# Wide cross attention: scores by three one-pass products of split queries and keys

### What does this kernel compute?

```python
def _L1_xattn_ref(inputs_q, inputs_kv, Wq, bq, Wk, bk, Wv, bv, Wo, bo):
    q = jnp.einsum('bsd,dhe->bshe', inputs_q, Wq) + bq
    k = jnp.einsum('bsd,dhe->bshe', inputs_kv, Wk) + bk
    v = jnp.einsum('bsd,dhe->bshe', inputs_kv, Wv) + bv
    q = q / jnp.sqrt(jnp.asarray(HD, dtype=q.dtype))
    scores = jnp.einsum('bqhd,bkhd->bhqk', q, k)
    weights = jax.nn.softmax(scores, axis=-1)
    ctx = jnp.einsum('bhqk,bkhd->bqhd', weights, v)
    out = jnp.einsum('bqhd,hde->bqe', ctx, Wo) + bo
    return out
...
x = x + _L1_xattn_ref(_layernorm(x, axis=-1), ctx_1024, ctx_1024, L1_xattn_Wq, ...)
```

### Which lines change?

Queries and keys are each split in two: a part rounded to the type float32r (`qhi`, `chi`), and the difference between the full value and it (`qlo`, `clo`), in the same type. A score is now qhi*chi + qhi*clo + qlo*chi, three matmuls that accumulate in the same bank, each over 402 columns; the product qlo*clo is left out. ScalarE writes `qhi` where it wrote `qT`, VectorE makes `qlo` from the same PSUM bank, and GpSimd makes `chi` and `clo` once for each batch, for the next batch during heads 2 and 3 of this one, and for the first batch at the start of the stage.

```diff
...
 from concourse import mybir
 
 F32 = mybir.dt.float32
+F32R = mybir.dt.float32r
 BF16 = mybir.dt.bfloat16
 I32 = mybir.dt.int32
 ALU = mybir.AluOpType
...
         s = Stage(nc, ctx, g.sems, name + "_heads")
         kv = [s.sb(f"context{i}", [P, KT, P]) for i in range(2)]
         a_head = s.sb("a_head", [P, P + 1])
-        qT = [s.sb(f"qT{i}", [P, 2 * P]) for i in range(2)]
+        qhi = [s.sb(f"qhi{i}", [P, 2 * P], F32R) for i in range(2)]
+        qlo = [s.sb(f"qlo{i}", [P, 2 * P], F32R) for i in range(2)]
+        chi = [s.sb(f"chi{i}", [P, KEYS + 1], F32R) for i in range(2)]
+        clo = [s.sb(f"clo{i}", [P, KEYS + 1], F32R) for i in range(2)]
         probs = [s.sb(f"probs{i}", [P, KEYS]) for i in range(2)]
         pT = [s.sb(f"pT{i}", [P, KT, 2 * P]) for i in range(2)]
         mixed = s.sb("mixed", [P, 2 * P])
...
         inverse = s.sb("inverse", [P, 2, 2])
         kv_loaded = [s.sem(f"kv_loaded{i}") for i in range(2)]
         a_copied, q_product, q_ready = s.sem("a_copied"), s.sem("q_product"), s.sem("q_ready")
+        qlo_ready, pad_cleared = s.sem("qlo_ready"), s.sem("pad_cleared")
+        chi_ready, clo_ready = s.sem("chi_ready"), s.sem("clo_ready")
         scores_ready, parts_ready, peak_ready = s.sem("scores_ready"), s.sem("parts_ready"), s.sem("peak_ready")
         shift_ready, exp_done = s.sem("shift_ready"), s.sem("exp_done")
         transposed = [s.sem(f"transposed{i}") for i in range(2)]
...
         cbf = cb[:, :, :].rearrange("p t h -> p (t h)")
         LAST = BATCHES * HEADS - 1
         QUARTER = KEYS // 4
+        WIDE = QUARTER + 2
 
         EARLY = KT // 2
         block = ctx.enter_context(nc.Block())
...
         def _(pool):
             def take(b, h):
                 pool.wait_ge(q_ready, b * HEADS + h)
+                pool.wait_ge(qlo_ready, b * HEADS + h)
                 pool.tensor_copy(a_head[:, :], A[:, :, :].rearrange("p h c -> p (h c)")[
                     :, bass.ds(h * (P + 1), P + 1)]).then_inc(a_copied, 1)
 
-
+            def split_high(b, slot):
+
+                wait(pool, scores_ready, (b - 1) * (4 * HEADS))
+                pool.tensor_copy(chi[slot][:, 0:KEYS], g.ctxT[:, b, :]).then_inc(chi_ready, 1)
+
+            def split_low(b, slot):
+
+                pool.wait_ge(chi_ready, b + 1)
+                pool.tensor_tensor(clo[slot][:, 0:KEYS], g.ctxT[:, b, :], chi[slot][:, 0:KEYS], ALU.subtract)\
+                    .then_inc(clo_ready, 1)
+
+            def batch(b, slot):
+                for h in range(HEADS):
+                    if b or h:
+                        take(b, h)
+                    if h == 2 and b + 1 < BATCHES:
+                        split_high(b + 1, 1 - slot)
+                    if h == 3 and b + 1 < BATCHES:
+                        split_low(b + 1, 1 - slot)
+
+            for i in range(2):
+                for t in (chi[i], clo[i]):
+                    pool.memset(t[:, KEYS:KEYS + 1].bitcast(F32), 0.0).then_inc(pad_cleared, 1)
+            split_high(0, 0)
+            split_low(0, 0)
             pool.tensor_copy(a_head[:, :], A[:, 0, :]).then_inc(a_copied, 1)
-            with pool.Fori(1, HEADS) as h:
-                take(0, h)
-            with pool.Fori(1, BATCHES) as b:
-                with pool.Fori(0, HEADS) as h:
-                    take(b, h)
+            for b in range(BATCHES):
+                batch(b, b % 2)
 
         @block.tensor
         def _(pe):
...
                 pe.matmul(q_ps, a_head[:, 0:P], hT[:, bass.ds(b * (2 * P), 2 * P)], start=True, stop=True)\
                     .then_inc(q_product, 1)
 
-            def scores(n, b, k, q):
+            def scores(n, slot, k, q):
+
 
 
                 u = n * 2 + q
+                rows = slice(q * P, (q + 1) * P)
+
+                def keys(part, bank):
+                    return part[slot][:, bank * QUARTER:bank * QUARTER + WIDE]
+
                 pe.wait_ge(q_ready, n + 1)
-                for i, (bank, width) in enumerate(((3, QUARTER + 1), (2, QUARTER + 1), (0, QUARTER), (1, QUARTER))):
-
+                for i, pair in enumerate(((3, 2), (0, 1))):
+                    for bank in pair:
+                        if bank == 3:
+                            wait(pe, exp_done, u * 2 - 1)
+                        if bank == 2:
+                            wait(pe, exp_done, u * 2)
+                        pe.matmul(score[:, bank, 0:WIDE], qhi[k][:, rows], keys(chi, bank), start=True, stop=False)
+                        pe.matmul(score[:, bank, 0:WIDE], qhi[k][:, rows], keys(clo, bank), start=False, stop=False)
                     if i == 0:
-                        wait(pe, exp_done, u * 2 - 1)
-                    if i == 1:
-                        wait(pe, exp_done, u * 2)
-                    ins = pe.matmul(score[:, bank, 0:width], qT[k][:, q * P:(q + 1) * P],
-                                    g.ctxT[:, b, bank * QUARTER:bank * QUARTER + width], start=True, stop=True)
-                    if i % 2 == 1:
-                        ins.then_inc(scores_ready, 1)
+                        pe.wait_ge(qlo_ready, n + 1)
+                    for bank in pair:
+                        ins = pe.matmul(score[:, bank, 0:WIDE], qlo[k][:, rows], keys(chi, bank), start=False,
+                                        stop=True)
+                    ins.then_inc(scores_ready, 1)
 
             def transposes(n, q, groups):
                 u = n * 2 + q
...
 
             def step(b, h, k, slot, before):
                 n = b * HEADS + h
+                if isinstance(h, int) and h == 0:
+                    pe.wait_ge(chi_ready, b + 1)
+                    pe.wait_ge(clo_ready, b + 1)
                 if isinstance(h, int) and h == 1:
 
                     pe.wait_ge(kv_loaded[slot], (b - slot) * 16 + 32)
                 project(n, b)
                 if before >= 2:
                     mix_tiles(n - 2, k, slot_of(h, slot, 2), range(EARLY, EARLY + 2))
-                scores(n, b, k, 0)
+                scores(n, slot, k, 0)
                 if before >= 1:
                     transposes(n - 1, 1, (0, 1))
                 if before >= 2:
...
                     mix_tiles(n - 2, k, slot_of(h, slot, 2), range(EARLY + 4, KT))
                 if before >= 1:
                     transposes(n - 1, 1, (3,))
-                scores(n, b, k, 1)
+                scores(n, slot, k, 1)
                 transposes(n, 0, (0, 1))
                 if before >= 1:
                     mix_tiles(n - 1, 1 - k, slot_of(h, slot, 1), range(0, 2))
...
                     mix_tiles(n - 1, 1 - k, slot_of(h, slot, 1), range(2, EARLY))
                 transposes(n, 0, (3,))
 
+            pe.wait_ge(pad_cleared, 4)
             walk(pe, step)
             mix_tiles(LAST - 1, 0, 1, range(EARLY, KT))
             transposes(LAST, 1, range(4))
...
             def step(b, h, k, slot, before):
                 n = b * HEADS + h
                 act.wait_ge(q_product, n + 1)
-                act.activation(qT[k][:, :], q_ps, ACT.Identity, bias=a_head[:, P:P + 1]).then_inc(q_ready, 1)
+                wait(act, qlo_ready, n - 1)
+                act.activation(qhi[k][:, :], q_ps, ACT.Identity, bias=a_head[:, P:P + 1]).then_inc(q_ready, 1)
                 if before >= 1:
                     copy_groups(act, 0, copy, n - 1, 1 - k, 1, (0,))
                 exps(n, k, 0)
...
                                                    scalar=inverse[:, k, q:q + 1], in1=rows, op0=ALU.mult, op1=ALU.add)
                 ins.then_inc(out_added, 1)
 
+            def query_rest(n, k):
+                dve.wait_ge(q_ready, n + 1)
+                dve.scalar_tensor_tensor(out=qlo[k][:, :], in0=q_ps, scalar=a_head[:, P:P + 1], in1=qhi[k][:, :],
+                                         op0=ALU.add, op1=ALU.subtract).then_inc(qlo_ready, 1)
+
             def step(b, h, k, slot, before):
                 n = b * HEADS + h
+                query_rest(n, k)
                 shifts(b, h, n, 0)
                 if before >= 1:
                     inverses(n - 1, 1 - k)
```

### What does the profiler show before the change?

One profiled execution on the slowest core, in us unless ns is written; L12 is line 12 of the kernel. 1 busy time (PEld: TensorE's weight loads), 2 busy tenths in 40 slices (PEclk: granted clock), 3 DMA queues, 4 the chain that ended last, 5 costly groups with the idle time before them and its releaser, 6 DMA issues. The chain is left out here.

```text
span 3754.0 us, 56616 instructions
## 1 busy us (share of the span) xinstructions
PE 3296.0 (88%) x18140; PEld 2124.1 (57%) x18140; DVE 2139.7 (57%) x3815; ACT 1843.3 (49%) x3711; POOL 253.1 (7%) x260
## 2 busy tenths in 40 slices
PE   3359999999278778865999999999999999999996
PEld 2132333333145435534677777777777777777774
DVE  3568888887156656653445555555455455455454
ACT  2225777777156646633344444444444444444442
POOL 0030000000033223300000000000000000000000
PEclk7688999999678988896999999999999999999998
DMA  3052211211400000001000000000000000000000
GB/s 84 20 196 53 53 45 48 51 45 28 39 1 1 6 15 1 0 6 26 18 0 5 5 0 9 0 0 9 0 9 0 0 9 0 9 0 0 0 0 13
DMA packets 148950, 75.51 MB, mean 20 GB/s; under 512 B 101026, under 2 KB 139580, under 8 KB 148860
## 3 DMA queue, kind: packets, MB, share of 16 engines
q1 hardware_dynamic: 148860, 74.36, 7.8%
HBM read 52.77 MB, written 21.17 MB: 20 GB/s over the span
## 5 line engine op out<-in xcount | busy, mean ns | idle before, releaser
L704 PE MATMUL banks<-L_xattn_heads_pT,L_xattn_heads_context 128*128 128x256 f32 (+1 forms) x3328 | 823.2, 379 | 0.0
L678 PE MATMUL banks<-contextT,L_xattn_heads_qT 128*128 (+2 forms) x2048 | 740.4, 504 | 4.5 <-ACT L_xattn_heads_probs L777 2.3
L770 ACT ACTIVATE L_xattn_heads_pT<-banks 128x512 f32<-128x512 f32 x512 | 305.1, 596 | 749.1 <-PE banks L691 749.0
L704 PEld LDWEIGHTS banks<-L_xattn_heads_pT,L_xattn_heads_context 128*128 128x128 f32 (+1 forms) x3328 | 593.2, 190 | 59.6
L1346 DVE TENSOR_REDUCE L_xattn_heads_peaks<-banks 128x1 f32<-128x802 f32 x512 | 502.2, 989 | 78.5 <-PE banks L1216 70.9
L1324 ACT ACTIVATE L_xattn_heads_probsT<-banks 128x512 f32<-128x512 f32 (+1 forms) x832 | 458.0, 595 | 144.0 <-PE banks L1254 142.2
L678 PEld LDWEIGHTS banks<-contextT,L_xattn_heads_qT 128*128 128x128 f32 x2048 | 369.0, 190 | 267.5 <-issue 28.4
L813 DVE TENSOR_REDUCE L_xattn_heads_peak<-banks 128x1 f32<-128x802 f32 x256 | 254.2, 993 | 442.7 <-PE banks L678 442.7
L691 PE MATMUL banks<-ident,L_xattn_heads_probs 128*128 128x128 f32 (+1 forms) x3328 | 488.7, 273 | 2.0 <-ACT L_xattn_heads_pT L770 0.9
L691 PEld LDWEIGHTS banks<-ident,L_xattn_heads_probs 128*128 128x128 f32 (+1 forms) x3328 | 401.9, 140 | 123.0 <-issue 51.2
L764 DVE COPY L_xattn_heads_pT<-banks 128x512 f32<-128x512 f32 (+1 forms) x512 | 250.0, 488 | 299.5 <-PE banks L691 299.5
(11 more groups left out here) (360 smaller groups left out, 3498.5 us busy)
## 6 DMA issues: line engine op xcount, KB each, us to landing
L_xattn_keys<-L_xattn_kv_parts SPq DMA_DIRECT2D x24, 400.2 KB, 3.8
L_xattn_kstack<-L_xattn_keys SPq DMA_DIRECT2D x64, 150.1 KB
L_xattn_values<-L_xattn_kv_values SPq DMA_DIRECT2D x8, 936.0 KB, 4.4
L_xattn_values<-L_xattn_values SPq DMA_DIRECT2D x32, 234.0 KB
L_xattn_kstack<-L_xattn_keys SPq DMA_DIRECT2D x64, 100.1 KB
context_raw<-in_ctx_dram SPq DMA_DIRECT2D x8, 768.0 KB
L_xattn_heads_context<-in_ctx_dram SPq DMA_DIRECT2D x8, 768.0 KB
L_xattn_kstack<-L_xattn_keys SPq DMA_DIRECT2D x64, 50.0 KB
```

Of the source, the lines that this page charges most:

```text
L678: ins = pe.matmul(score[:, bank, 0:width], qT[k][:, q * P:(q + 1) * P], g.ctxT[:, b, bank * QUARTER:bank * QUARTER + width], start=True, s ...
L704: ins = pe.matmul(mix, kv[slot][0:rows, t, :], pT[k][0:rows, t, :], start=(t == 0), stop=(t == KT - 1))
L770: return act.activation(o, i, ACT.Copy)
```

### How fast was the old version?

| what | value |
|---|---|
| three runs, us | 3750.23, 3751.53, 3761.74 |
| median, us | 3751.53 |
| span of the profiled execution, us | 3754.0 |
| TensorE busy | 3296.0 us, 88% of the span |
| VectorE busy | 2139.7 us, 57% |
| ScalarE busy | 1843.3 us, 49% |
| GpSimd busy | 253.1 us, 7% |
| mean granted TensorE clock | 0.930 |

### What was predicted before the run?

TensorE was taken to set the time where the change acts. From 3751.5 us, 154 us saved on 256 score units and 7 us added for the first key split gave 3605 us, between 3565 and 3650.

### What happened to the run time?

Change in run time: -2.7%.

The changed kernel takes 3652.69 us, the median of four runs (3646.89 to 3663.54), against 3751.29 us before, the median of four too. The ratio is 0.9727 with a 95% interval from 0.9709 to 0.9745, so some 102 us are gone. The profiled execution is the slowest of the four, with a time of its own of 3663.54 us and a span of 3661.8 us.

The account below looks back on a forecast made before the run.

Parts of the forecast that it names:

- What the gain comes from: Score matmuls on TensorE, which sets the time: 12 one-pass instructions a unit replace 8 two-pass ones, saving 154 us over 256 units.
- the time of the old score unit: Two score units in each head on TensorE, read as 2.85 and 2.91 us for 8 instructions, taken as 2.88 us.
- The new unit: A changed score unit on TensorE: 12 one-pass instructions over 402 columns, some 0.19 us each, 2.28 us in all.
- the wait of bank 2: Bank 2 of the next unit waits 3.6 us from last score to second exponential's end; little was counted for it.
- chain of 5.5 us: Between two units: 2.28 + 3.60 - 0.38 us, said to just fit the shorter unit distance, shrunk from 6.33 to 5.73 us.
- The remainder of the queries on VectorE: Making the queries' remainder on VectorE was claimed to be hidden behind the first four score matmuls.
- The start of the stage: GpSimd splits the first batch's keys before the stage: two passes of at most 3.7 us, once, about 7 us.
- The way to the other side: Rounded type not one-pass: 0.356 us an instruction, unit 4.27 us, kernel near 4110 us; slower in all given 0.05.

### Why was the prediction right in kind and too large in size?

The forecast was 3605 us, in a range from 3565 to 3650, and 0.93 for faster. The kernel is faster, and lies at the upper end of the range: its median of 3652.69 us is 2.7 us beyond, and the forecast's 3751.5 us times the ratio are 3649. By the medians 98.6 us (102 by the ratio) were gained where 146 were forecast. The direction and the mechanism came true; the size was missed by a third.

**What the gain comes from: right.** The forecast said that TensorE sets the pace in this stage, and that each of three one-pass float32r products takes about a quarter of what a full fp32 product takes, which is four passes in two instructions. The trace shows both. TensorE is busy for 499 of 500 us in the stretch from 2500 to 3000 us. A full product took 2 x 337 = 674 ns from start to start, and three one-pass products take 3 x 184 = 552. That is the main cause of the measured outcome: 256 units x (8 x 0.337 - 12 x 0.184) us = 125 us less on TensorE. With one of the three products left out, the stage lost a further 164 us of the 188 that four matmuls of 0.184 us in each unit are worth, and with nine of the twelve matmuls widened from 402 to 512 columns it grew by 110.6 us, where 9 x 0.049 x 256 = 113 were added. So the time of TensorE's matmuls is what the stage is paid in. The section "TensorE Precision Notes" of the page "FP8 and Floating Point Precision" of the Trainium skill gives four passes for true fp32; the distances of 337 ns for two passes over 401 columns, and 170 ns for one pass over 402 with the four parts in bf16, agree.

**The step that failed: the time of the old score unit.** The forecast took it as 2.88 us, the mean of the rows' durations of 2.85 and 2.91 us for eight instructions. But such a row lasts to the modelled end of its last matmul, while the next instruction starts 0.16 us earlier: the score row that starts at 2801.45 us and lasts 2.85 ends at 2804.30, and the transposes behind it start at 2804.14. From start to start the old unit took 2.72 us on average, and (2.88 - 2.72) x 256 = 41 us of the forecast gain were never there. The page "Perfetto Trace Analysis" of the Trainium skill says in "Identifying the Most-Contended Engine" that the busy share of matmuls is no good measure of how close a kernel is to its roofline, because pipelined instructions look smaller in the trace; here the single record looks longer than what it costs, 500 against 337 ns. The rival cause was that the splitting itself takes the missing gain back. With the splits made but the old products kept, the stage lengthened by 16.4 us, not by 50.

**The new unit: right by luck.** 2.28 us was forecast, and 2.30 us measured with its waits. The same overlap had made the 0.19 us for one matmul too long: the mixing instructions from which it was worked out, taken as 0.236 us each, come every 0.216, and with that the forecast's own working gives 0.17, the pace of bf16. A float32r matmul took 0.184, so 2.21 us for twelve, and waits that were not foreseen filled the other 0.09 us.

**The waits: partly missed.** The forecast counted little for the wait of bank 2 on the exponentials of the unit before, since its chain of 5.5 us just fitted into 5.73. The wait is there: in the second unit of a head one distance is 239 ns instead of 184, 0.055 x 128 = 7 us, none of which the old second unit had; with one product left out it cost 22 us more. The chain ended with the exponential's row, but the weight load that waits begins 0.14 us after that row's end, behind a further record of ScalarE, and then no matmul covers the load of 188 ns: with the parts in bf16, whose load takes 98 ns, it began at the same time and the distance was 170 ns. The remainder of the queries on VectorE is hidden, as forecast, but the wait that protects it is not: it stood on ScalarE between the wait for the query product and the activation, and with the two waits exchanged the stage fell from 1806.0 to 1797.9 us.

**The start of the stage: right.** About 7 us were forecast for the first batch's keys. On the timeline of the changed kernel, GpSimd at the start of the stage:

```profile
1810.40 1.52 POOL L662 CAST L_xattn_heads_chi<-contextT 128x1601 fp32r<-128x1601 f32 x1
1812.01 3.55 POOL L667 TENSOR_TENSOR L_xattn_heads_clo<-contextT,L_xattn_heads_chi 128x1601 fp32r<-128x1601 f32 x1
1815.50 0.29 POOL L684 COPY L_xattn_heads_a_head<-L_xattn_A 128x129 f32<-128x129 f32 x1
1815.94 1.19 PE L693 MATMUL banks<-L_xattn_hT,L_xattn_heads_a_head 128*128 128x256 f32 x2 [6.48 <-POOL L_xattn_heads_a_head L684]
```

TensorE's first product waits for the copy that stands behind both passes, and the first score comes 7.4 us into the stage instead of 2.1: 5.3 us.

Together: -125 + 5 (start) + 8 (order of waits) + 7 (exponentials) = -105 us, against the 101 us by which the stage is shorter. Four microseconds are not assigned.

**The way to the other side: wrong.** The forecast named a float32r that does not run in one pass, and 4110 us. A float32r matmul of 402 columns took 184 ns, near the 170 of a bf16 one, so one pass is what it takes.

### What carries over to other kernels?

Price an instruction of a pipelined engine by the distance from its start to the next start, over many of them; the duration of a row, alone or summed over a few, includes an end that the next instruction does not wait for. Three one-pass products cost 552 ns here where a full fp32 product cost 674, so the exchange pays while TensorE is what is waited for, and what is saved there brings the next wait closer: with two products, 24 of 188 us were not repaid. Where an instruction stands at the end of two waits, put the one that is long fulfilled first: the other order cost 8 us in 128 heads.

### What did the runs show of the hardware that was not expected?

A float32r matmul is paced 14 ns slower than a bf16 one in the same place, 184 against 170 ns for 402 columns, and takes 231 to 235 ns for 512 columns. Whether that is a gap for each matmul or a slower column stays open; it is not a weight load of 184 ns alone, which would have left 512 columns at 216 ns.

A float32r weight load of 128x128 took 188 ns, a bf16 one 98, and behind a wait the difference shows: from the start of the load to the second matmul passed 0.29 us with float32r and 0.19 with bf16.

A wait that is already fulfilled is not free on ScalarE when it stands last: with it between the wait for the query product and the activation, the activation came 0.08 us later.
